# Loading x in long rows, making the identity on chip, and moving comparisons and a bias in a two-layer kernel on eight cores

### What does this kernel compute?

```python
x = x + lightning(LN(x))   # 16 heads of 128, 4 key/value heads, rope, decay by chunk, output weights
x = x + ffn(LN(x))         # below
x = x + attention(LN(x))   # 16 query heads in 4 groups, head size 16, causal softmax, output weights, bias bo
x = x + ffn(LN(x))

def ffn(x):                # K = 64 rows of the 1024 of each batch
    weights = x @ W_r + b_r
    vals, idx = top_k(weights, K)
    threshold = vals[:, -1]
    h = gelu(x[idx] @ W1 + b1)
    blk = h @ W2 + b2
    out = zeros_like(x).at[idx].add(blk * (vals * (vals > threshold))[..., None])
    return out + x * ~(weights > threshold)
```

### What does the change do?

- x is one array of 4 KB rows per partition and half (it is laid out so on the host), and is loaded in two DMAs of 512 KB instead of four of 256 KB. The five figures per row that stood behind each tile of x (mean, variance and so on) go into a tensor of their own, `row`.
- The identity is made by POOL (a memset and an `affine_select`) and not loaded.
- The output weights of the first group, 512 KB, are loaded behind the rope and decay tables and not ahead of them.
- DVE takes the statistics of both halves, then normalises the first half, then finishes the moments of the second. The normalisation itself is a `scalar_tensor_tensor` and no longer a `tensor_scalar`.
- 18 small matmuls without a use are put between the first transposes and the first projection, and the numbers of those at the end of layer 1 change.
- At the end of layer 1 the comparisons of tile 5 with the earlier ones go from DVE to ACT and PE, as those of tiles 6 and 7 did; its own comparison on DVE goes behind the last addition to x and the last statistics. Tile 6 is normalised by DVE and no longer by ACT.
- In the attention `bo` is added by tile (8 instructions of 256 columns) and no longer by half (2 of 1024), and POOL first waits until four value products are done.

```diff
-        self.x = sb("x_sb", [P, T, XW])
+        self.x = sb("x_sb", [P, T, D])
+        self.row = sb("row", [P, T, 8])
...
-WARM_START = 72
-WARM_L1 = (8, 11, 8, 1)
+WARM_START, WARM_TURNED = 72, 18
+WARM_L1 = (3, 6, 9, 3)
...
-        ahead = [scores[:, i, :].bitcast(BF16) for i in range(2)]
+        ahead = [v_dec[:, 0, :].bitcast(BF16)] + [scores[:, i, :].bitcast(BF16) for i in range(2)]
...
-            def load_x(i):
-                rows = slice(i * 2 * P, (i + 1) * 2 * P)
-                sp.dma_start(x_sb[:, 2 * i:2 * i + 2, 0:D], io["x"][rows, :].rearrange("(t p) d -> p t d", p=P))\
-                  .then_inc(x_loaded[i], 16)
+            def load_x(f):
+                tiles = slice(f * CHUNKS, (f + 1) * CHUNKS)
+                sp.dma_start(x_sb[:, tiles, :], io["x"][:, tiles, :]).then_inc(x_loaded[f], 16)
...
-            load_x(0)
-            load_x(1)
-            sp.dma_start(ident[:, :], io["identity"]).then_inc(ident_in, 16)
-            load_x(2)
-            load_x(3)
+            for f in range(HALVES):
+                load_x(f)
             load_weights(0)
             for dst, name in ((cos, "cos"), (sin, "sin")):
                 sp.dma_start(dst[:, :], io[name]).then_inc(rope_in, 16)
+            sp.dma_start(vdecay[:, :], io["vdecay"]).then_inc(tables_in, 16)
             for dst, name in ((decay, "decay"), (outer, "outer")):
                 sp.dma_start(dst[:, :, :], io[name]).then_inc(tables_in, 16)
-            sp.dma_start(vdecay[:, :], io["vdecay"]).then_inc(tables_in, 16)
+            load_output_weights(0)
...
-                    nc.vector.tensor_scalar(xn[:, t, :], x_sb[:, t, 0:D], moments[:, t, 0:1], rstd[:, f, i:i + 1],
-                                            ALU.subtract, ALU.mult).then_inc(xn_ready, 1)
+                    nc.vector.scalar_tensor_tensor(xn[:, t, :], x_sb[:, t, 0:D], moments[:, t, 0:1], rstd[:, f, i:i + 1].to_broadcast([P, D]),
+                                                   ALU.subtract, ALU.mult).then_inc(xn_ready, 1)
...
+            stats_of(0)
             moments_of(0)
+            stats_of(1)
+            layernorm(0)
             moments_of(1)
-            layernorm(0)
             low_weights(0, [0])
...
-                if s == NSTEPS - 1:
-
-                    count(s)
...
             add_out(NSTEPS - 1)
             dve.wait_ge(x_added, adds_before(NSTEPS))
             router.statistics(dve, T - 1, dot_scraps)
+            count(NSTEPS - 1)
+            router.normalise(dve, nc.vector, T - 2)
...
+                    if s == NSTEPS - 1:
+                        act.wait_ge(weights_taken, t)
+                        act.wait_ge(v_dec_lowed, updates_before(NSTEPS))
+                        router.compare_ahead(act, t, weights_row, ahead[0:1])
                     take_weights(t)
+                    if s == NSTEPS - 1:
+                        router.less_ahead(act, t, ahead[0:1])
                     router.normalise_on_act(act, t, t)
...
             take_weights(T - 2)
-            router.normalise_on_act(act, T - 2, T - 2)
...
+            nc.gpsimd.memset(ident[:, :], 1.0).then_inc(ident_ready, 1)
+            pool.wait_ge(ident_ready, 1)
+            nc.gpsimd.affine_select(out=ident[:, :], in_=ident[:, :], compare_op=ALU.is_equal, fill=0.0, base=0,
+                                    pattern=[[1, P]], channel_multiplier=-1).then_inc(ident_ready, 1)
...
-            pe.wait_ge(ident_in, 16)
+            pe.wait_ge(ident_ready, 2)
             turn_input(0)
+            for _ in range(WARM_TURNED):
+                nc.tensor.matmul(ps_o[0][:, 0:P], m.ones_b[:, :], m.ones_b[:, :], start=True, stop=True)
...
             spread(T - 2)
+            router.sum_ahead(pe, T - 3, ahead[0:1], sums_bank(T - 3))
             keep_warm(WARM_L1[1])
-            router.sum_ahead(pe, T - 2, ahead[0:1], ps_s[0])
             spread(T - 1)
+            router.sum_ahead(pe, T - 2, ahead[1:2], sums_bank(T - 2))
             keep_warm(WARM_L1[2])
-            router.sum_ahead(pe, T - 1, ahead[1:2], ps_s[1])
+            router.sum_ahead(pe, T - 1, ahead[2:3], sums_bank(T - 1))
...
-                x = x_sb[:, f * ST:(f + 1) * ST, 0:D]
-                nc.gpsimd.tensor_tensor(x, x, w.bo[:, :].unsqueeze(1).to_broadcast([P, ST, D]), ALU.add).then_inc(bias_added, 1)
+                for t in range(f * ST, (f + 1) * ST):
+                    last = nc.gpsimd.tensor_tensor(x_sb[:, t, 0:D], x_sb[:, t, 0:D], w.bo[:, :], ALU.add)
+                last.then_inc(bias_added, 1)
...
             rotate_second_half()
+            pool.wait_ge(probs_used, RING)
             for f in range(2):
                 add_bias(f)
```

More of the change, by code:

```diff
@@ L17 @@
 EPS = 1e-5
-XW = D + 8
-MEAN, VAR, RSTD, DOT, WEIGHT = range(D, D + 5)
+MEAN, VAR, RSTD, DOT, WEIGHT = range(5)
 CAPACITY = 64
@@ L126, in statistics @@
         for t in tiles:
-            last = nc.vector.bn_aggr(x[:, t, MEAN:MEAN + 2], self.stats[:, t, :])
+            last = nc.vector.bn_aggr(self.m.row[:, t, MEAN:MEAN + 2], self.stats[:, t, :])
         last.then_inc(self.moments_ready, 1)
@@ L130, in statistics @@
         at = self.span(a)
-        nc.vector.tensor_scalar(self.var_eps[:, at], x[:, at, VAR], EPS, None, ALU.add).then_inc(self.var_ready, 1)
+        nc.vector.tensor_scalar(self.var_eps[:, at], self.m.row[:, at, VAR], EPS, None, ALU.add).then_inc(self.var_ready, 1)
         if a:
@@ L135, in statistics @@
         for i, t in enumerate(tiles):
-            last = nc.vector.scalar_tensor_tensor(scraps[i], x[:, t, 0:D], x[:, t, MEAN:MEAN + 1], self.m.wr[:, :],
-                                                  ALU.subtract, ALU.mult, accum_out=x[:, t, DOT:DOT + 1])
+            last = nc.vector.scalar_tensor_tensor(scraps[i], x[:, t, 0:D], self.m.row[:, t, MEAN:MEAN + 1], self.m.wr[:, :],
+                                                  ALU.subtract, ALU.mult, accum_out=self.m.row[:, t, DOT:DOT + 1])
         last.then_inc(self.dots_ready, 1)
@@ L142, in root @@
         pool.wait_ge(self.var_ready, a + 1)
-        self.nc.gpsimd.tensor_tensor(self.m.x[:, at, RSTD], self.var_eps[:, at], self.m.minus_half[:, 0:len(self.arrivals[a])], ALU.pow)\
+        self.nc.gpsimd.tensor_tensor(self.m.row[:, at, RSTD], self.var_eps[:, at], self.m.minus_half[:, 0:len(self.arrivals[a])], ALU.pow)\
             .then_inc(self.rstd_ready, 1)
@@ L150, in normalise @@
         for t in self.arrivals[a]:
-            last = ops.tensor_scalar(self.m.xn[:, t, :], x[:, t, 0:D], x[:, t, MEAN:MEAN + 1], x[:, t, RSTD:RSTD + 1],
+            last = ops.tensor_scalar(self.m.xn[:, t, :], x[:, t, 0:D], self.m.row[:, t, MEAN:MEAN + 1], self.m.row[:, t, RSTD:RSTD + 1],
                                      ALU.subtract, ALU.mult)
@@ L157, in negate_root @@
         pool.wait_ge(self.rstd_ready, a + 1)
-        self.nc.gpsimd.tensor_scalar(self.minus_rstd[:, at], self.m.x[:, at, RSTD], -1.0, None, ALU.mult).then_inc(self.minus_ready, 1)
+        self.nc.gpsimd.tensor_scalar(self.minus_rstd[:, at], self.m.row[:, at, RSTD], -1.0, None, ALU.mult).then_inc(self.minus_ready, 1)
     def normalise_on_act(self, act, a, n):
@@ L164, in normalise_on_act @@
         for t in tiles:
-            last = nc.scalar.activation(xn[:, t, :], x[:, t, 0:D], ACT.Identity, bias=x[:, t, MEAN:MEAN + 1], scale=-1.0)
+            last = nc.scalar.activation(xn[:, t, :], x[:, t, 0:D], ACT.Identity, bias=self.m.row[:, t, MEAN:MEAN + 1], scale=-1.0)
         last.then_inc(self.centred, 1)
@@ L172, in weigh @@
     def weigh(self, pool, a):
-        x = self.m.x
         pool.wait_ge(self.rstd_ready, a + 1)
@@ L178, in weigh @@
         for t in self.arrivals[a]:
-            last = self.nc.gpsimd.tensor_scalar(x[:, t, WEIGHT:WEIGHT + 1], x[:, t, DOT:DOT + 1], x[:, t, RSTD:RSTD + 1],
+            last = self.nc.gpsimd.tensor_scalar(self.m.row[:, t, WEIGHT:WEIGHT + 1], self.m.row[:, t, DOT:DOT + 1], self.m.row[:, t, RSTD:RSTD + 1],
                                                 self.m.br[:, 0:1], ALU.mult, ALU.add)
@@ L186, in spread @@
         for i, t in enumerate(self.arrivals[a]):
-            last = self.nc.tensor.transpose(bank[:, i * P:(i + 1) * P], self.m.x[:, t, WEIGHT:WEIGHT + 1].to_broadcast([P, P]),
+            last = self.nc.tensor.transpose(bank[:, i * P:(i + 1) * P], self.m.row[:, t, WEIGHT:WEIGHT + 1].to_broadcast([P, P]),
                                             self.m.ident[:, :])
@@ L199, in compare_ahead @@
         for i, t in enumerate(self.arrivals[a]):
-            self.nc.scalar.activation(results[i][:, 0:earlier], row[:, 0:earlier], ACT.Sign, bias=self.m.x[:, t, WEIGHT:WEIGHT + 1],
+            self.nc.scalar.activation(results[i][:, 0:earlier], row[:, 0:earlier], ACT.Sign, bias=self.m.row[:, t, WEIGHT:WEIGHT + 1],
                                       scale=-1.0).then_inc(self.signs_ready, 1)
@@ L237, in count @@
             self.nc.vector.tensor_scalar(scraps[self.compares % len(scraps)][:, cols], row[:, cols],
```

(62 more changed lines are left out.)

### What did one profiled run look like?

The page is one execution under the profiler, slowest core; times in us unless marked ns, Lnnn a source line. Parts: engine busy times, 40 slices in busy tenths (PEclk is TensorE's granted clock), DMA queues, the critical chain, the costliest instruction groups (busy, mean ns, idle before and its releaser), DMA issues. The chain is left out here.

```text
span 386.3 us, 6382 instructions; the slowest of 8 cores (380.4 to 386.3 us)
## 1 busy us (share of the span) xinstructions
PE 359.8 (93%) x2180; PEld 262.7 (68%) x2180; DVE 264.0 (68%) x615; ACT 202.6 (52%) x422; POOL 166.8 (43%) x167
## 2 busy tenths in 40 slices
PE   6788999999989999999999999999998999999885
PEld 5575776867778878877778777768664464446564
DVE  3686976766796667795668788873868545573941
ACT  1478675557754466765466574444226235461542
POOL 2266646637665346475556776351207000030500
PEclk9699899999999999999999999999999669999998
DMA  7983121000101000000000000046000000000001
GB/s 181 340 273 134 57 68 56 1 0 2 65 5 56 2 0 0 3 1 2 0 2 0 1 3 1 1 129 186 2 0 1 2 0 2 0 2 1 2 2 55
DMA packets 8914, 15.75 MB, mean 41 GB/s; under 512 B 2737, under 2 KB 6322, under 8 KB 8498
## 3 DMA queue, kind: packets, MB, share of 16 engines
q1 hardware_dynamic: 8882, 15.34, 13.1%
HBM read 14.81 MB, written 0.52 MB: 40 GB/s over the span
## 5 line engine op out<-in xcount | busy, mean ns | idle before, releaser
L853 POOL TENSOR_TENSOR swapped<-swapped,sin_sb 128x512 f32<-128x512 f32 x40 | 52.9, 1324 | 44.1 <-ACT swapped L740 43.9
L875 POOL TENSOR_TENSOR v_dec_lo<-v_dec,v_dec_hi 128x512 fp32r<-128x512 f32 x28 | 37.6, 1344 | 38.3 <-ACT v_dec_hi L775 38.3
L918 PE MATMUL proj<-xnT_hi,wkq_hi 128*128 128x512 f32 x74 | 43.3, 585 | 1.7 <-DVE xnT_lo L541 1.4
L865 POOL TENSOR_TENSOR q_dec<-qT,outer_sb 128x512 f32<-128x512 f32 x28 | 39.4, 1406 | 4.0 <-DVE qT L555 4.0
L739 ACT ACTIVATE swapped<-proj 64x512 f32<-64x512 f32 x37 | 22.0, 595 | 29.2 <-PE proj L918 29.2
L595 DVE TENSOR_TENSOR oT_lo<-ps_o,oT_hi 128x512 fp32r<-128x512 f32 x28 | 19.3, 688 | 25.1 <-ACT oT_hi L784 25.1
L764 ACT ACTIVATE v_dec<-v_rows,vdecay_sb 128x128 f32<-128x128 f32 x112 | 35.6, 390 | 0.2
L784 ACT ACTIVATE oT_hi<-ps_o 128x512 fp32r<-128x512 f32 x28 | 16.7, 595 | 36.0 <-PE ps_o L988 36.0
L985 PE MATMUL ps_o<-q_dec,state 128*128 128x128 f32 x224 | 31.0, 283 | 3.7 <-issue 3.0
L988 PE MATMUL ps_o<-scores,v_rows 128*128 128x512 f32 x64 | 33.6, 608 | 0.0
L970 PE MATMUL ps_s<-qT,kT 128*128 128x512 f32 x64 | 33.2, 600 | 0.1
(11 more groups left out here) (292 smaller groups left out, 865.5 us busy)
## 6 DMA issues: line engine op xcount, KB each, us to landing
raw_kq<-in_wkq SPq DMA_DIRECT2D x4, 640.0 KB, 6.0
raw_wo<-in_wo SPq DMA_DIRECT2D x4, 512.0 KB, 4.3
w<-in_w SPq DMA_DIRECT2D x2, 1024.0 KB
x_sb<-in_x SPq DMA_DIRECT2D x4, 256.0 KB, 4.5
decay_sb<-in_decay SPq DMA_DIRECT2D x1, 1024.0 KB, 14.2
outer_sb<-in_outer SPq DMA_DIRECT2D x1, 1024.0 KB, 15.1
rope_c<-in_a_rope SPq DMA_DIRECT2D x1, 1024.0 KB, 7.9
raw_v<-in_wv SPq DMA_DIRECT2D x1, 512.0 KB, 9.1
```

The lines of the kernel that those rows point to most:

```text
L853: nc.gpsimd.tensor_tensor(swapped[:, r % NSWAP, :], swapped[:, r % NSWAP, :], sin[:, f * HALF:(f + 1) * HALF], ALU.mult)\
L865: nc.gpsimd.tensor_tensor(q_dec[:, s % 2, :, :], qT[:, f, :, i * P:(i + 1) * P], outer[:, g * GROUP:(g + 1) * GROUP, :], ALU.mult).then_in ...
L875: nc.gpsimd.tensor_tensor(v_dec_lo[:, n % 2, :], v_dec[:, n % 2, :], v_dec_hi[:, n % 2, :].bitcast(F32), ALU.subtract)\
L918: last = nc.tensor.matmul(dst, lhs(k, a), rhs(k, b), start=i == 0, stop=i == len(PRODUCTS) - 1)
```

### How long did it take before?

| what | value |
|---|---|
| median of three runs | 387.61 us |
| the profiled execution's own time | 388.03 us |
| its span, slowest core (core 6) | 386.3 us |
| spans of cores 0 to 7 | 383.0, 384.2, 380.4, 381.9, 380.5, 383.4, 386.3, 381.5 us |
| mean granted TensorE clock of cores 0 to 7 | 0.980, 0.976, 0.987, 0.984, 0.988, 0.976, 0.966, 0.985 |
| PE busy | 359.8 us, 93% |
| DVE, ACT, POOL busy | 264.0, 202.6, 166.8 us |
| core 6, 14.50 to 18.50 us | PE busy 3.93 us, granted clock 0.50 |
| core 6, 290.00 to 301.00 us | PE busy 8.52 us, granted clock 1.00 |
| core 6, 305.00 to 310.00 and 310.00 to 315.00 us | PE busy 5.00 us each, granted clock 0.50 |
| core 2, the same two stretches | PE busy 5.00 and 4.75 us, granted clock 1.00 |
| core 0, 300.00 to 305.00 and 305.00 to 310.00 us | granted clock 0.75 and 0.91 |

### What was expected?

PE, busy for 93% of the span, was taken to pace the kernel. Gains of 1.3 + 1.2 + 1.8 + 1.6 + 3.0 = 8.9 us, less about 0.7, gave 379.4 us, range 375.5 to 383.5 us.

### What happened to the run time?

The edit hardly moved the run time (-0.49%).

The kernel with the change takes 385.70 us (median of 21 runs, 383.23 to 401.90); the kernel before takes 387.92 us beside it (385.78 to 429.56). The ratio is 0.9951, with a 95% interval of 0.993 to 0.9973: half a per cent faster, where 2% was forecast. The time lies above the range.

A forecast was written before the change was run, and what follows sets the result against it.

The forecast's parts named there:

- the start: Start: longer x loads and normalising before the second moments bring normalisation from 10.39 to about 9.1 us, 1.3 us, plus 1.2 us.
- the end of layer 1: End of layer 1: with tile 5's comparisons moved off DVE, statistics, weight and last comparisons all come 1.8 us earlier.
- a wait of PE in the attention: Attention: PE idles 1.64 us for DVE's tiny row-maxima operations beside POOL's bias; moving and cutting the bias gives back 1.6 us.
- the clock behind that wait: Attention, after PE's gap: the slowest core's clock falls to 0.50 for over 10 us; without the gap, 3 us more.
- where it now meets other maxima: Attention: the moved bias meets other row maxima, a deduction of about 0.7 us from the gains.
- The forecast's own way to end slower: Attention: eight shorter bias additions hold up DVE amid later maxima, clocks fall to 0.50, 5 us more, 391 us; slower 0.03.
- the clock and the chain behind it: Start: 18 small matmuls bridge PE's idle time, the 4 us at clock 0.50 may run at 1.00, ACT, POOL, DVE follow: 1.2 us.

### Why the prediction missed

The time was forecast as 379.4 us (375.5 to 383.5): 2.5 us from the start, 1.8 from the end of layer 1, 1.6 from a wait of PE in the attention and 3.0 from the clock behind that wait, 8.9 us in all, less 0.7. It came out as 385.70 us, 0.9951 of before.

**The main cause: the bias was not moved out of the way but onto the next row maxima.** The forecast priced this part highest, 1.6 us of PE's wait and 3 us of clock on the slowest core, against 0.7 us "where it now meets other maxima". Measured, the stage where the bias had stood became 2.86 us shorter in the middle core, and the following one 2.90 us longer, which is nothing in sum. The wait for four value products lets POOL start at 303.12 us on one core; DVE's three operations on 128 x 8 elements come at 305.89 us, while POOL is at it until 308.67 us, and take 0.76, 0.65 and 0.65 us where they take 0.17 each alone. PE idles 1.79 us for them. With the wait set to six products and nothing else changed, they take 0.17 us each again, PE waits 0.24 us, and the kernel takes 380.04 to 382.43 us, a ratio of 0.9831. With the bias as it was before, the other changes kept, it takes 382.70 and 383.76 us, a ratio of 0.9888: the bias's part of the change brought nothing. In the kernel before, moving the bias alone, to the quiet place, gives 0.9888.

The step that failed is the 0.7 us for the bias among other maxima, a term for which the forecast gave no row: it measured 2.90 us in the middle core and took the whole gain back. A DVE operation of 0.17 us waits up to one whole addition of 0.69 us (5.55 us for eight), and three of them stand in a row on the way to PE: 1.54 us, about as much as the two long additions had cost PE (1.64 us). The size of the gain was about right, only not at this place: between the ratios 0.9831 and 0.9951 lie 4.7 us (an estimate from two ratios, the first of them uncertain by 0.65%), where 1.6 and 3.0 us were forecast. The later maxima's place could have been read from the timeline before: on one core the tiny operations stood at 310.90 to 311.31 us, 2.45 us behind the taking of the first sums, and that stands right behind the fourth value product, which the diff names as the start. The forecast's own way to end slower named this collision, and was given 3 in 100; the collision happened, and the other gains covered its cost.

The Trainium skill ("SBUF — State Buffer", section "Who interferes with whom") says that VectorE and GpSimd share a pair of ports that one instruction holds for its whole length, that VectorE's instructions with two SBUF inputs and those in a two-port mode contend for it, and that its reductions do not. The traces agree in this: two reductions from PSUM took 2.36 us beside the bias and 2.36 us without it, and the tiny operations waited for about one addition each. The second of the three, a `tensor_scalar`, has one SBUF input and waited too; in which mode it ran no run here shows.

**The clock.** The forecast took the fall of the clock as bad luck of the slowest core that would go with the stall. The link is borne out: without the stall no core of two runs (the changed kernel and the kernel before, each with the bias behind six products) had half clock between 260 and 350 us, and with the stall eight of eight had (before, six of eight), though only three of eight with the same stall and x in four loads. A moved stall moves the fall with it. The granted clock of a core was 1.00 in the 4 us of the stall, where PE was busy for 2.21 us, and 0.57 in the next 4 us. What the forecast left out is that the clock has other places to fall. Between 346 and 360 us PE waits 1.83 to 1.89 us for POOL in every kernel, and half clock followed this wait on 5 of 32 cores in the four kernels with the stall (0 of 8 before, 1 with the change) and on 17 of 32 in the four without it; it cost about 1.4 us each time. That a core freed of the first fall is likelier to have the second is thus suggested, not shown: with the bias as before, three cores had both. The slowest core of the changed kernel had half clock from 254.0, 312.0 and 366.7 us, 17 us in all between the start and the store, as much as the slowest core before (from 39.0 and 301.9 us). The Trainium skill ("TensorE: Matmul & The Clock Gate", section "What's actually happening") gives the two levels as 1.2 and 2.4 GHz; the traces agree, as matmuls of 512 columns started 0.43 us apart at granted clock 0.50 and 0.23 to 0.24 us apart at 1.00, and each took 0.63 and 0.39 to 0.40 us.

**The start.** Forecast: the normalisation at 9.1 us and not 10.39. Measured: 10.76 us in the middle core, 9.43 to 11.61 over the cores. What failed is that two longer loads would arrive earlier. The first tiles are usable only when a whole half has landed: DVE's first statistics start at 7.5 us (middle core), and at 3.8 us in the kernel before. From there four statistics, the moments and POOL's root take 3.25 us up to the normalisation on seven of eight cores, so the landing sets it. The two loads also landed side by side: on core 0 packets for 512 KB of x had ended by 4.50 us and for all 1024 KB by 7.38 us, but DVE could start on the first half only at 6.93 us. The long rows brought little: the middle packet of 4,096 bytes took 159 ns between 2 and 3 us on core 0 and one of 1,024 bytes 46 ns, which is 26 and 22 bytes per ns, while the mean ones, 223 and 48 ns, give 18 and 21. With x in four loads of 256 KB the normalisation starts at 9.68 us, so 0.7 of the 1.3 us forecast was there to have. The other half of this step was right: the time from the normalisation to the first transposes of k fell by 1.3 us (12.18 to 10.88, differences of the medians), where 1.2 was forecast for the clock and the chain behind it: half clock between 10 and 21 us lasted 6.8 us or more on every core before, and lasts 3.4 us on five cores and 6.8 on two and is absent on one. It fell although four normalisations now take 1.67 us, as `scalar_tensor_tensor`, and not 1.38. The sum for the start is 0.93 us where 2.5 was forecast.

**The end of layer 1.** Forecast 1.8 us. The addition came 1.8 us earlier, as forecast (2.00 us and not 3.81 behind the start of the last projection), but the FFN only 0.95 us. The rest, 0.85 us, stood in the diff and was not summed: nine matmuls without a use ahead of the last sum of comparisons where eight had stood, and three behind it where one had. With seven and one the stage took 7.71 us and not 8.56.

**Not forecast:** the last 18.34 us became 17.50 us on the middle core.

Adding up the middle core's stages: 0.93 - 0.10 + 0.95 + 2.86 - 2.90 + 0.84 = 2.6 us, 2.2 in the spans. So what the change gained came from the start, the end of layer 1 and the last stage, and nothing of it from the attention. With the three flaws mended together (bias behind six products, four loads, fewer matmuls) the kernel took 379.67 and 379.90 us, where 379.4 was forecast for the change; that it comes so near is in part luck, as the start gave less than forecast and the last stage, which wasn't forecast, gave 0.84 us.

### What carries over to other kernels?

Before work is moved behind a wait, look in the timeline what the other engines do at the instant that the wait names: an addition on POOL costs nothing beside DVE's reductions from PSUM (8.77 us for the stage, as without it) and 1.5 to 1.6 us beside three tiny operations that PE waits for, in large or in small pieces. Small pieces limit each wait to one piece, but a chain of three pays three times. A load that is made longer gives its first byte to the reader only when its last has landed (here at 7.5 us and not 3.8), so count from its landing. After a chain is shortened, count the matmuls without a use that stand behind it: here they kept 0.85 of 1.8 us.

### What did the runs show of the hardware?

- The last stage, from the reduction of the counts to the end, has a median of 17.47 to 17.50 us in the changed kernel and the five built on it, and is 18.29 us or longer on every core of the kernel before and the one built on that, though the last two stores are issued 13.83 and 14.65 us into the stage in both. In the last 10 us of the span, each of the eight cores of the kernel before and of the one built on it shows one packet of an instruction queue (8,192 bytes, 0.5 to 1.4 us) beside the store's, and no core of the six others shows one (on core 2, 14 and 13 such packets in the whole span). That the packet is the cause wasn't tried.
- A wait of PE of 1.6 to 1.8 us in a stretch that was otherwise busy was followed by half clock on six of eight cores at its old place (twice), on eight of eight at its new one, but on three of eight in the run with four loads, where the stall was the same. Why one core's clock falls and another's doesn't stays open. Falls in various places are one reason why the changed kernel's cores differ by 7.2 us in their spans, the landing of x is another (2.2 us between the first and the last normalisation).
- A DMA of 512 KB landed late and unevenly where others followed it at once: first statistics at 4.1 to 8.4 us over the cores, against 3.4 to 4.2 us for one of 256 KB in the kernel before. Packets for the first 512 KB of x had ended by 3.5 to 4.6 us on cores 0, 3, 5 and 6 and by 5.6 to 6.8 us on the other four; in the kernel before it was 3.9 to 4.6 us on all eight. The Trainium skill ("DMA: Bandwidth & Descriptors", section "Why a DMA increments its semaphore by 16 and not by 1") says that one DMA runs on up to 16 engines that finish independently and that the semaphore counts them all; no run here shows the engines' shares apart.
